# Reordering the opening of a fused FFN, LoRA and codebook kernel: a LoRA tile ahead of a weight unit, table set-up in three parts, three matmul passes

**Profile.** How to read it: one execution, slowest core, us unless ns; L and a number is a source line. 1 busy time by engine, 2 the same in 40 slices (tenths; PEclk the granted TensorE clock), 3 DMA queues, 4 the chain that set the end, 5 groups by cost and what they waited for, 6 DMA issues and landing times.

```text
span 1765.0 us, 27990 instructions
## 1 busy us (share of the span) xinstructions
PE 1753.1 (99%) x8209; PEld 1465.4 (83%) x8209; DVE 1493.1 (85%) x2934; ACT 665.1 (38%) x895; POOL 157.9 (9%) x292
## 2 busy tenths in 40 slices
PE   8999999999999999999999999999999999999999
PEld 6788888888888888888888888888888888888887
DVE  7899897988988898988988898898988898896553
ACT  5433444324433344325433344225433343322221
POOL 5000000010000001011000001011000000000000
PEclk9999999999999999999999999999999999999999
DMA  7755545454555545455555545455545445445553
GB/s 204 221 181 169 165 148 161 156 174 143 184 164 170 176 124 183 158 160 157 177 169 170 164 136 180 148 167 167 150 140 157 136 138 184 149 143 191 190 191 102
DMA packets 161557, 288.75 MB, mean 164 GB/s; under 512 B 18122, under 2 KB 99546, under 8 KB 161098
## 3 DMA queue, kind: packets, MB, share of 16 engines
q1 hardware_dynamic: 149034, 256.69, 45.1%
q0 software_dynamic: 12448, 31.33, 7.3%
HBM read 266.39 MB, written 43.84 MB: 176 GB/s over the span
## 4 chain that ended last, share of the span: by engine, by line
PE 97%; SPq 1%; DMA 1%; issue 0%; DVE 0%; ACT 0%; DVEq 0%
PE gate_ps L1277 9%; PE gate_ps L1278 9%; PE gate_ps L1279 9%; PE up_ps L1277 8%; PE up_ps L1279 8%; PE up_ps L1278 8%; PE t_wide L1277 6%; PE t_wide L1279 6%; PE out_ps L1277 6%; PE t_wide L1278 6%; PE out_ps L1279 6%; PE out_ps L1278 6%; PE up_ps L1307 2%; PE gate_ps L1307 2%; PE t_wide L1408 1%; PE gate_ps L1408 1%
## 5 line engine op out<-in xcount | busy, mean ns | idle before, releaser
L616 ACT ACTIVATE w_hi<-w_raw 128x1024 fp32r<-128x1024 f32 x320 | 340.7, 1066 | 771.6 <-PE up_ps L1279 207.8
L874 DVE TENSOR_TENSOR w_lo<-w_raw,w_hi 128x1024 fp32r<-128x1024 f32 x298 | 363.8, 1222 | 127.2 <-ACT w_hi L616 123.3
L995 DVE COPY_PREDICATED room<-q_mask,code_ps 128x256 f32<-128x256 uint8 (+1 forms) x840 | 361.8, 480 | 2.9
L1277 PE MATMUL gate_ps<-x_both,w_hi 128*128 128x512 f32 (+1 forms) x712 | 281.6, 395 | 1.1 <-DVE x_both L881 1.0
L1279 PE MATMUL gate_ps<-x_both,w_lo 128*128 128x512 f32 (+1 forms) x712 | 278.6, 391 | 0.0
L1278 PE MATMUL gate_ps<-x_both,w_hi 128*128 128x512 f32 (+1 forms) x712 | 278.3, 391 | 0.0
L989 DVE TENSOR_SCALAR q_mask<-room,thr 128x256 uint8<-128x256 f32 (+1 forms) x840 | 271.6, 364 | 0.7
L1277 PE MATMUL up_ps<-x_both,w_hi 128*128 128x512 f32 x672 | 261.9, 390 | 0.6 <-DVE w_lo L933 0.6
L1279 PE MATMUL up_ps<-x_both,w_lo 128*128 128x512 f32 x672 | 261.5, 389 | 0.0
L1278 PE MATMUL up_ps<-x_both,w_hi 128*128 128x512 f32 x672 | 261.5, 389 | 0.0
L616 ACT ACTIVATE b_stack<-b_raw 96x1024 fp32r<-96x1024 f32 (+1 forms) x119 | 111.4, 936 | 140.8 <-PE out_ps L1279 70.1
(11 more groups left out here) (178 smaller groups left out, 2415.8 us busy)
## 6 DMA issues: line engine op xcount, KB each, us to landing
w_raw<-w_in SPq DMA_DIRECT2D x267, 512.0 KB, 3.9
b_raw<-bgu_gathered SPq DMA_DIRECT2D x258, 128.0 KB, 2.5
w_raw<-weff_scratch SPq DMA_DIRECT2D x32, 512.0 KB, 4.1
bgu_gathered<-bgu_in SPq DMA_DIRECT2D x24, 352.0 KB
x_scratch<-x POOLq DMA_DIRECT2D x32, 256.0 KB, 3.7
out<-x SPq DMA_DIRECT2D x31, 256.0 KB, 2.2
ad_gathered<-ad_in SPq DMA_DIRECT2D x32, 192.0 KB
w_raw<-ad_gathered SPq DMA_DIRECT2D x12, 512.0 KB, 3.5
```

The costliest lines, as they stand in the source:

```text
L616: return nc.scalar.activation(dst, src, ACT.Copy)
L874: done = nc.vector.tensor_tensor(by_tile(w_lo, c % SLOTS), raw_by_tile(c, last), f32(by_tile(w_hi, c % SLOTS)), ALU.subtract)
L995: add(lambda: nc.vector.copy_predicated(target, q_mask[:, 2 * (i % 3) + chain, 0:width], code_of.to_broadcast([P, width])), after=0, befor ...
L1277: mm(out_ap, w_hi_ap, m_hi, start=start, stop=False)
```

**Timings so far.**

| | us |
|---|---|
| device time, three runs | 1765.78, 1767.55, 1767.89; median 1767.55 |
| profiled execution: its time / its span | 1766.59 / 1765.0 |
| TensorE busy | 1753.1 (99%) |
| VectorE busy | 1493.1 (85%) |
| ScalarE busy | 665.1 (38%) |
| 17 zero matmuls | from 2.93, 5.78 long |
| first matmul of gate 0, k = 0 / of gate 0, k = 2 | 8.82 / 13.72 |
| reciprocal of the scale on VectorE | from 26.04, 0.54 |
| the codebook's 21 steps on VectorE | from 34.43 to 38.76 |
| mean granted TensorE clock of the execution | 0.998 |

**Task.**

```python
# x: 2048 tokens (32 sequences of 64), H = 1024, F = 2752; an adapter per sequence, itok_B_2_6, rank 16
def lora_add(base, inp, A, B):
    t = einsum('bri,bni->bnr', A[idx], inp)
    return base + einsum('bor,bnr->bno', B[idx], t) * 0.5
gate = lora_add(x @ W_gate.T, x, A_gate, B_gate)
up   = lora_add(x @ W_up.T,   x, A_up,   B_up)
act  = silu(gate) * up
x    = x + lora_add(act @ W_down.T, act, A_down, B_down)
# second layer: its weight is quantized to a 32-entry codebook
delta = lora_B @ lora_A * 0.5
cb    = codebook / max(abs(codebook));  scale = exp(scale_log)
norm  = (weight + delta) / scale            # groups of 128 columns
q     = cb[searchsorted((cb[:-1] + cb[1:]) / 2, norm)]
w_eff = ((q - norm) + norm) * scale + delta
x     = x + x @ w_eff.T
```

**Modification.** The first group's first pass of the gate and up loop is taken out of the loop, and in it B's third tile is rounded, and split, ahead of unit 9 on ScalarE and VectorE (`b_first=1`). The 21 codebook steps are cut into 5, 3 and 13 with other work between them. The reciprocal moves behind the split of unit 5. The adapter, mask and codebook loads are issued by GpSimd after the seventh step of its exponential. `first_units` makes, per two k tiles, all high by high products, then low by high, then high by low, each with waits of its own. 13 zero matmuls are made in place of 17.

```diff
--- before.py
+++ after.py
@@ -27,7 +27,7 @@
 FC = 3
 HT = H // P
 HALF_TG = TG // 2
-WARM = 17
+WARM = 13
 EARLY = 6
 UNIT = KT * P
 
@@ -504,10 +504,6 @@
             pool.sem_inc(x1_free, BUFFERS)
             pool.sem_inc(piece_stored, 1)
             pool.dma_start(e_scale, slog_in).then_inc(slog_loaded, 16)
-            pool.dma_start(code[:, :], code_in[0:1, :].to_broadcast([P, NCODE])).then_inc(code_loaded, 16)
-            load_adapter(0, 0, q_b_first)
-            pool.dma_start(mask_gu[:, :], mask_gu_in).then_inc(masks_loaded, 16)
-
             wait(slog_loaded, 16)
             chain = [
                 lambda: nc.gpsimd.tensor_scalar(sx, sx, -110.0, 92.0, ALU.max, ALU.min),
@@ -541,6 +537,10 @@
                 if n:
                     pool.wait_ge(exp_step, n)
                 make().then_inc(exp_step, 1)
+                if n == 6:
+                    load_adapter(0, 0, q_b_first)
+                    pool.dma_start(mask_gu[:, :], mask_gu_in).then_inc(masks_loaded, 16)
+                    pool.dma_start(code[:, :], code_in[0:1, :].to_broadcast([P, NCODE])).then_inc(code_loaded, 16)
             wait(scale_ready, 1)
             pool.dma_start(scale_d[0, :, :], e_scale).then_inc(scale_stored, 16)
             pool.dma_start(scale_d[1, :, :], e_recip).then_inc(scale_stored, 16)
@@ -741,7 +741,7 @@
                 round_act(g * FT, 0, act_hi[:, 0:1, :])
                 round_unit(7, half)
 
-            def gate_up(g):
+            def gate_up(g, first=False):
                 base, half = g * U_FFN, g * (U_FFN // 2)
 
                 def done(v):
@@ -759,10 +759,10 @@
                     copy(q_acc2[:, 0:width], code[:, MID:MID + 1].to_broadcast([P, width]))
                     copy(q_acc[:, 0:width], code[:, 0:1].to_broadcast([P, width])).then_inc(q_begun, 1)
 
-                def pairs(i, at):
+                def pairs(i, at, b_first=None):
                     for k in range(8):
 
-                        late = at and k == 7
+                        late = k == b_first
                         act.wait_ge(unit_done, base + i * 8 + (5 + k))
                         if not late:
                             round_unit(8 + at * 8 + k, half + (i - at) * 4)
@@ -781,9 +781,14 @@
                             round_act(g * FT + q, 1 + k // 2, act_hi[:, bass.ds(q, 1), :])
                         if k == 4:
                             round_ab(g * NPIECE + i + 1, PIECES[at + 1][1])
-                with loop(act, 4) as i:
-                    pairs(i, 0)
-                pairs(4, 4)
+                if first:
+                    pairs(0, 0, 1)
+                    with loop(act, 3) as i:
+                        pairs(i + 1, 0)
+                else:
+                    with loop(act, 4) as i:
+                        pairs(i, 0)
+                pairs(4, 4, 7)
                 done(44)
                 round_unit(48, half)
                 paired(NT)
@@ -832,7 +837,7 @@
                         round_unit(SLOTS + v, half, True)
 
             opening(0, True)
-            gate_up(0)
+            gate_up(0, True)
             with loop(act, NG - 1) as g:
                 down(g, False)
                 opening(g + 1)
@@ -1150,9 +1155,6 @@
                     split_unit(5, base + 5)
                 join_gu(g, 0)
                 sum_gu(g, 0)
-                if first:
-                    dve.wait_ge(exp_step, EXP_STEPS)
-                    nc.vector.reciprocal(e_recip, e_scale).then_inc(scale_ready, 1)
                 join_gu(g, 1)
                 place_lo(g, 0)
                 sum_gu(g, 1)
@@ -1160,25 +1162,31 @@
                 if first:
                     split_b(0, 2 * P)
                     split_unit(5, base + 5)
+                    dve.wait_ge(exp_step, EXP_STEPS)
+                    nc.vector.reciprocal(e_recip, e_scale).then_inc(scale_ready, 1)
                 split_unit(6, base + 6)
                 if first:
                     dve.wait_ge(code_loaded, 16)
-                    codebook(range(0, len(chain)))
+                    codebook(range(0, 5))
                 split_b(g * LN_B + 1, 2 * P, b_second if first else b_raw)
                 product(g * FT, 0)
+                if first:
+                    codebook(range(5, 8))
                 split_act(g * FT, 0, slice(0, 1))
+                if first:
+                    codebook(range(8, len(chain)))
                 split_unit(7, base + 7)
 
-            def gate_up(g):
+            def gate_up(g, first=False):
                 base = g * U_FFN
 
                 def done(v):
                     dve.wait_ge(unit_done, base + (v + 1))
 
-                def pairs(i, at):
+                def pairs(i, at, b_first=None):
                     steps = piece_steps(g * NPIECE + i, 256, g * 5 + i)
                     for k in range(8):
-                        late = at and k == 7
+                        late = k == b_first
                         if not late:
                             split_unit(8 + at * 8 + k, base + i * 8 + (8 + k))
                         if k % 2 == 1:
@@ -1197,9 +1205,14 @@
                             share(steps, k, 6)
                         if k == 4:
                             split_ab(g * NPIECE + i + 1, PIECES[at + 1][1])
-                with loop(dve, 4) as i:
-                    pairs(i, 0)
-                pairs(4, 4)
+                if first:
+                    pairs(0, 0, 1)
+                    with loop(dve, 3) as i:
+                        pairs(i + 1, 0)
+                else:
+                    with loop(dve, 4) as i:
+                        pairs(i, 0)
+                pairs(4, 4, 7)
                 split_unit(48, base + 48)
                 dve.wait_ge(silu_done, g * FT + 22)
                 nc.vector.tensor_tensor(gated[0:FREST, 1, :], gated[FREST:P, 1, :], gate_ps[1][FREST:P, :],
@@ -1336,15 +1349,24 @@
             def first_units():
 
                 for at in range(0, KT, 2):
+                    tiles = [(k, slice(k * P, (k + 1) * P)) for k in range(at, at + 2)]
                     for c, out_ap in ((U_G0, gate_ps[0]), (U_UP0, up_ps[0])):
+                        if c == U_G0:
+                            pe.wait_ge(w_rounded, 1)
+                        else:
+                            pe.wait_ge(up_first_rounded, 1 + at // (KT // 2))
+                        for k, cols in tiles:
+                            pe.wait_ge(x_rounded, k + 1)
+                            mm(out_ap[:, :], w_hi[:, c, cols], x_hi[:, k, :], start=k == 0, stop=False)
                         if c == U_UP0 and at < KT // 2:
                             pe.wait_ge(up_first_split, 1)
                         else:
                             pe.wait_ge(w_split, c + 1)
-                        for k in range(at, at + 2):
+                        for k, cols in tiles:
+                            mm(out_ap[:, :], w_lo[:, c, cols], x_hi[:, k, :], start=False, stop=False)
+                        for k, cols in tiles:
                             pe.wait_ge(x_split, k + 1)
-                            cols = slice(k * P, (k + 1) * P)
-                            last = three(out_ap[:, :], w_hi[:, c, cols], w_lo[:, c, cols], x_hi[:, k, :], x_lo[:, k, :], k == 0)
+                            last = mm(out_ap[:, :], w_hi[:, c, cols], x_lo[:, k, :], start=False, stop=False)
                         if at == KT - 2:
                             last.then_inc(unit_done, 1)
 
```

**Forecast.** TensorE, busy for 99% of the span, sets the end. Third B tile's earlier start 3.4 us plus clock 2.3 us make 5.7, less 0.3 given back at the fourth tile: 1762.2 us, range 1758.5 to 1765.8.

**Outcome.** The edit hardly moved the run time (-0.17%).

The kernel with the change takes 1764.72 us (median of 22 runs, 1761.09 to 1767.74), the kernel before 1767.67 us (median of 22, 1762.53 to 1770.76). The ratio is 0.9983, 95% interval 0.9977 to 0.9990. That is 2.95 us less, where 5.4 had been forecast (1762.2 against 1767.55).

What follows compares the result with a forecast made beforehand.

Steps and rivals of the forecast that it cites:

- the 0.2% that had been held likely: Whole kernel: faster by over 0.2% was given chance 0.72, within 0.2% 0.24, slower by over 0.2% 0.04.
- The faster opening by itself is worth nothing: Opening: gate 0 begins about 0.9 us earlier, but these gains end in the wait for the third B tile, adding nothing.
- The first wait: First LoRA B tile: TensorE's wait of 0.62 us stays, since only the reciprocal's 0.54 us leaves VectorE's chain.
- The third wait shrinks to 1.5 us: Third LoRA B tile: TensorE's wait falls from 3.27 to 1.5 us; its product starts about 52.0, not 55.40: 3.4 us.
- The fourth tile gives back only 0.3 us: Fourth LoRA B tile: asked for at about 64.0, ready at 65.9 before; load moves ahead some 1.5 us; 0.3 lost.
- The clock's 2.3 us on top: TensorE's clock behind the third B tile's wait: no longer brought down, worth 2.3 us more.
- 1.3 us of idling leaves the clock up: Third B tile: the forecast expected 1.5 us of TensorE idling not to bring the clock down, as 0.87 did not.
- Every microsecond taken in the opening reaches the end: First 80 us: TensorE follows without a gap afterwards, so every microsecond of idle time or lost clock taken there reaches the end.
- The strongest way to no gain: Third B tile: small loads or DMA traffic hold VectorE, a 3 us wait stays, the clock falls; 1767.5 us.

**Why the prediction was right, and where it was not.**

**The outcome.** The forecast was 1762.2 us with a range of 1758.5 to 1765.8; the kernel took 1764.72. The side was right and the time inside the range, but the gain of 2.95 us (0.17%, interval 0.10 to 0.23%) is 0.55 of the forecast's, and under the 0.2% that had been held likely.

**The main cause of the gain** is that B's third LoRA tile is no longer rounded and split behind weight unit 9, which lands late. In the traces its product starts at 51.42 us instead of 55.40, after a wait of 1.29 us instead of 3.27. With the rest of the change in place but without that order the kernel takes 1768.14 us against 1767.67, ratio 0.9999 (0.9990 to 1.0008): nothing. With it alone the kernel takes 1765.81 us, ratio 0.9991 (0.9980 to 1.0002), which is not clear of nothing. With both it is 0.9983 (0.9977 to 0.9990). The mean granted clock on record for each execution goes the same way: it was 1.000 in 3 of the 50 executions of the kernel before that were run beside the variants, in none of 11 with that order left out, in 4 of 11 with it alone, and in 6 of 22 with the whole change. How much the rest adds on top of the order can't be told from intervals that overlap.

**The faster opening by itself is worth nothing: right.** The prediction held that its gains end in the third wait. They do: with the order put back, TensorE stood before the third tile for 6.64 us instead of 3.27, and started its product at 56.52, in an execution near the slowest of its kernel. The rest of the change had moved the first LoRA product from 32.09 to 31.30 and the second from 40.06 to 38.15, and VectorE had the second tile in time. The first wait stayed (0.87 us), as held.

**The third wait shrinks to 1.5 us: right in the trace of the change, but partly by luck.** It was 1.29 us, and the product came at 51.42 where about 52.0 had been forecast. In the fastest execution with the same order of work it was 0.26 us. With the fourth tile ahead of unit 11 too, and with eight gathers left out, it was 2.08 and 2.78 us, and the clock fell behind it there (0.50 and 0.54 from 52 to 58 us). What sets it is the landing of unit 8: VectorE splits that unit and makes its quantization steps first. Unit 8 was rounded at 43.74, 44.86, 45.52 and 46.36 us in the traces with waits of 0.26, 1.29, 2.08 and 2.78 us; in the second of these the tile's own rounding held VectorE for 0.24 us more. The forecast took one time for it, from the trace of before.

**The fourth tile gives back only 0.3 us: wrong, and the main failed step.** The prediction let the load of the fourth tile move ahead by some 1.5 us. What the tile in fact stood behind was unit 11, in ScalarE's order. The issue of unit 11's load moved by 4.0 us, from 57.56 to 53.58, but the unit was rounded at 61.71 as before (61.75): the load took 8.1 us instead of 4.2. In the trace of before it was issued 0.6 us after unit 10 had been rounded (56.95). With the change it was issued 3.6 us before unit 10 was rounded (57.21), and unit 11 followed 4.5 us behind that one. In the 6 us from 52 us on, the 16 DMA engines were 0.98 busy, at 262 GB/s. So with the change it is no longer the issue of the load but the transfers already under way that set its landing. With eight gathers of B tiles left out, unit 10 was in by 53.95 and the load of unit 11, issued behind it, took 4.0 us. How much of the 8.1 us is the gathers' and how much the load of unit 10's is not shown apart. The fourth tile, rounded behind unit 11, was ready at 65.9 us as before, while TensorE came 6.5 us earlier: a wait of 2.41 us. Put ahead of unit 11 too, the fourth tile was split by 61.7 us and made no wait, and the kernel takes 1763.42 us, ratio 0.9971 (0.9960 to 0.9982). That interval overlaps the one of the change, and TensorE came so late in that trace (66.94) that it would not have waited for a tile ready at 65.9 either.

**The clock's 2.3 us on top: the step was too sure.** That 1.3 us of idling leaves the clock up was right: with the 1.29 us it stood at 1.00 from 46 to 58 us, as it had in the trace of before with the 0.87 us (1.00 from 38 to 44 us). But the fall was not removed with the wait; it moved behind the new one. Its size was the same, 3.4 us of granted clock in the trace of either kernel (windows at 0.69 and 0.75 over 6 us each; 0.79 over 16 us). At the fifth tile TensorE's lead of 3.98 us had become 0.83: 2.41 us of that went to the wait, and 0.74 us are left. Of these, 0.5 come from where the two equal falls lay. Before, the granted clock over the 3.27 us of waiting was 0.82, so 0.6 us of the fall cost nothing; with the change it was 0.96 over the 2.41 us, and only 0.1 us was free. No run shows the 2.3 us that the forecast adds for the clock: the trace of before shows a fall of 3.4 us, of which 0.6 lay in the wait, so 2.8 us, and in the trace of the change 3.3 us of such a fall stayed.

Where unit 11 lands early, at 58.22 us in the fastest execution of the same order of work, the waits are 0.26 and 0.25 us, the clock stays at 1.00, and the lead at the fifth tile is 7.5 us. The forecast gain of 5.4 us lies between these two traces, as the median of 22 does.

How often each case occurs can be read from the mean granted clock of each execution, as one fall of 3.4 us takes 0.002 off a mean over 1765 us. With the change it was 1.000 in 6 of 22 executions (median 1762.17 us), 0.999 in 9 (1764.68) and 0.998 in 7 (1767.15). In the kernel before it was 1.000 in only 3 of 50 (1763.27), 0.999 in 18 (1767.03) and 0.998 or less in 29. What an execution at 0.999 did, no trace shows. So executions with the clock up are faster by several microseconds in either kernel, and the change makes them more frequent, but not the rule. The waits and the fall go together here, so these medians don't price the fall alone. With TensorE's first pass written out and 15 idle matmuls ahead of the two waits, the clock was 1.000 in 8 of 11 executions, against 4 of 10 without them, but the time did not move clear of that kernel's without them (1763.81 against 1764.07).

**Every microsecond taken in the opening reaches the end: not in this trace.** The lead of 0.83 us at the fifth tile ended as a span 1.1 us longer than before, and a wait of 1.72 us at about 1610 us, for a store of the output, lies between. Such a wait of 1.7 to 2.2 us stands in the traces of all four kernels with the faster opening and TensorE's pass in a loop. SyncE takes 5.0 to 5.5 us there to issue one store. In the other four traces (the kernel before, the order alone, and the two with TensorE's first pass written out) it takes 3.2 to 3.5 us, and the wait is absent. Why stays open. The medians don't show a steady cost of that size: with the pass written out the kernel takes 1764.07 us, 0.65 less, ratio 0.9982 (0.9972 to 0.9991).

**The strongest way to no gain** was put down to VectorE being held before the third tile by late small loads or DMA traffic, with a wait near 3 us and the clock down. In the trace of the change the wait came one tile further on, and through ScalarE, which waits for unit 11 in its program order. In the two traces with a third wait of 2.08 and 2.78 us it came as described, with unit 8 as the late load. No trace shows VectorE waiting for the small loads there.

**What to carry to other kernels.**

When a wait is made by order (a small, urgent tile behind a large load that is late), look at the next places of the same pattern before pricing the cure: the engine that is let go arrives earlier there, and the data need not. Moving the issue of a load forward bought nothing here, where the load before it was still under way and the DMA engines were 0.98 busy; look for both in that window first. The busy share alone doesn't tell how fast a load comes: in two executions with the engines 0.98 and 0.94 busy from 52 to 58 us, they moved 262 and 284 GB/s, and the load of unit 11 took 8.1 and 6.0 us. And price a wait of TensorE with the clock behind it (here 3.4 us behind waits of 2.08 to 3.27 us), but count that gain only if no other wait of the kind remains. Where executions differ this much, read the granted clock of each before taking one trace for the rule.

**What the runs showed of the hardware that was not expected.**

In six of the eight traces TensorE waited once for 2.08 us or more for a LoRA tile (2.08, 2.14, 2.41, 2.78, 3.27 and 6.64 us), and within or right behind each of these waits the granted clock fell; behind the waits for such tiles of 1.29 us or less it stayed at 1.00. The length alone doesn't decide: a wait of 2.2 us near 1610 us, in the trace without the eight gathers, left the clock at 1.00. For the five falls behind 2.08 to 3.27 us the loss was near 3.4 us of granted clock each, whatever the wait's length; behind the 6.64 us it was 5.2 us (6 x 0.38 + 6 x 0.48). The level reached is 0.50: of the 72 half-microsecond windows from 46 to 82 us in each of these six traces, all but two stand at 0.50 or 1.00, 13 of them at 0.50 (20 behind the 6.64 us). In the trace of before the clock went from 1.00 to 0.50 between 54.0 and 55.0 us, while TensorE stood idle (52.13 to 55.40), and was back at 1.00 by 61.5 us, with TensorE busy in every microsecond since 55.40.

The spread between executions of one program, about 7 us here (1761.09 to 1767.74), has causes that a trace shows: two traces of the same order of work, 1767.74 and 1759.77 us, differ by 6.6 us at the fifth tile already, from unit 11 landing 3.5 us later, the waits and the clock; the wait of 1.72 us near 1610 us stands only in the slower one.
